# A transformer decoder layer on one core: mixture-of-experts stage regrouped into three phases with 512-column steps, and its end in halves

## The edit

The 72 units become 36 steps of 512 columns in three phases. Phase one (8 steps) does half 0 of the first four experts, two hidden slices in one step; phase two (20 steps) does the other five experts for both halves at once, with matmuls of 512 columns; phase three (8 steps) does half 1 of the first four experts, the shared one last. TensorE is four steps ahead. The Gelu of a 512-column step in phase two is one instruction, and the high part is made right behind it on ScalarE, or by VectorE in every fourth step (every other one in phase three). VectorE makes every low part; GpSimd has none. All 18 weight chunks are split during the rounds, from three raw buffers instead of five; GpSimd also adds the output bias to the residual's base there, where a matmul did it. The b2 product is accumulated in the down bank of the shared expert. In the last rounds the transposed scores stand ahead of the values of the seventh block, and the last blocks of attention output are taken in another order. The final accumulation, transposition and store of half 1 are done in two pieces, the second store from ScalarE's queue. In the diff below, most removed lines are left out; they are in the kernel above.

```diff
-RAW = 5
+RAW = 3
-IN_STEPS = 15
-AHEAD = 6
-LAG = 4
+AHEAD = 4
+FIRST = 4
+SLOTS = 3
...
+        turns = ["att_t0", "out_w0", "x1_t0", "q0", "o7", "att2_t1", "wo1", "x2_t1", "gate1", "comb_t1", "fin0"]
         turn_no = {what: k for k, what in enumerate(turns)}
         def full(what):
             return turn_no[what] + 1
...
+        groups = [(o, 0, 1) for o in range(FIRST)] + [(o, 0, 2) for o in range(FIRST, EX)] \
+            + [(o, 1, 1) for o in list(range(1, FIRST)) + [0]]
+        steps = [(g, hc) for g in range(len(groups)) for hc in range(0, HC, 3 - groups[g][2])]
+        last_step = {g: k for k, (g, hc) in enumerate(steps)}
+        TOTAL = len(steps)
+        SECOND = 2 * FIRST
+        THIRD = SECOND + HC * (EX - FIRST)
+        FINAL = len(groups) - 1
+        def by_vector(s):
+            return s % 4 == 0 if s < SECOND else s % HC == 0 if s < THIRD else s % 2 == 1
+        def v_highs(s):
+            return sum(by_vector(k) for k in range(s + 1))
+        def gelus(s):
+            return sum(3 - groups[g][2] for g, hc in steps[:s + 1])
+        def down_bank(g):
+            return bank[(4, 5, 7)[g % 3]]
+        chunks = {1: (0,), 2: (1,), 3: (2,), 4: (3,), 5: (4, 5), 6: (6,), 7: (7, 8), 8: (9,), 9: (10, 11), 10: (12,),
+                  11: (13, 14), 12: (15,), 13: (16,), 14: (17,)}
...
+                if r == 4:
+                    pool.wait_ge(turn_full, full("x1_t0"))
+                    pool.wait_ge(a_full, a_no["x1_t1"] + 1)
+                    pool.tensor_tensor(x1[:, :, :], x1[:, :, :], rw("bo").unsqueeze(1).broadcast_to([P, NT, P]), ALU.add)\
+                        .then_inc(base_ready, 1)
...
                 if r == 14:
                     router_exp(0)
...
+                for k, m in enumerate(mine):
+                    if m % 2 and k:
                         weights_high(m)
                     weights_low(m)
...
+            inv_sqrt(4, 2)
+            router_exp(1)
...
+            def hidden(s):
+                g, hc = steps[s]
+                o, b, n = groups[g]
+                act.wait_ge(up_ready, s + 1)
+                if s >= 4:
+                    act.wait_ge(low_ready, s - 3)
+                for k in range(3 - n):
+                    w = n * S
+                    at_ = COL["b1"][0] + order[o] * HC + hc + k
+                    act.activation(hs(s)[:, k * w:(k + 1) * w], bank[s % 4][:, k * w:(k + 1) * w], ACT.Gelu,
+                                   bias=col[:, at_:at_ + 1]).then_inc(gelu_done, 1)
+            def hidden_high(s):
+                if by_vector(s):
+                    return
+                act.wait_ge(gelu_done, gelus(s))
+                if s >= SLOTS:
+                    act.wait_ge(down_done, s - SLOTS + 1)
+                act.activation(h_high[:, s % SLOTS, :], hs(s), ACT.Copy).then_inc(high_by_a, 1)
             def take_values(i):
                 exps(r, 1)
                 if r in a_after_t1:
                     other(a_after_t1[r])
...
+                for m in chunks.get(r, ()):
                     if m % 2 == 0:
                         weights_high(m)
...
+            for s in range(TOTAL):
+                if s == 2:
+                    act.wait_ge(pv_ready, STEPS)
+                hidden(s)
+                if s == 2:
+                    act.wait_ge(turn_full, full("att2_t1"))
+                    act.activation(att2_t[:, :], turn[:, 0:S], ACT.Identity, bias=bv_col[:, :]).then_inc(turn_free, 1)
+                hidden_high(s)
+                if s == 0:
+                    take_values(STEPS - 1)
+                if s == 1:
+                    act.wait_ge(comb0_full, 1)
+                    act.activation(comb_t[0:EX, :], bank[7][0:EX, 0:S], ACT.Copy).then_inc(comb0_free, 1)
+                if s == 5:
+                    act.wait_ge(turn_full, full("x2_t1"))
+                    take_x2(1, turn[:, 0:S], turn_free)
+                if s == SECOND + 2 + AHEAD:
+                    act.wait_ge(comb_stored, 16)
+                    act.wait_ge(down_done, last_step[0] + 1)
+                    take("comb_t1", comb_t[0:EX, :], turn[0:EX, 0:S])
+            act.wait_ge(fin_ready, 3)
...
-                if r >= 2:
+                if 2 <= r < LAST - 2:
                     values(r // 2 - 1, 2 * (r % 2))
+                if r == LAST - 1:
+                    values(STEPS - 2, 1)
                 scores_t(r, 1)
                 if r + 2 < LAST:
                     scores(r + 2, 1)
...
+                if r in v_after_t1 and r < LAST - 1:
                     for_vector(v_after_t1[r])
                 if r in a_after_t1:
                     for_scalar(a_after_t1[r])
-                if r >= 2:
+                if 2 <= r < LAST - 2:
                     values(r // 2 - 1, 2 * (r % 2) + 1)
...
+                if r == LAST - 2:
+                    values(STEPS - 2, 0)
+            values(STEPS - 2, 2)
+            values(STEPS - 2, 3)
+            def up(s):
+                g, hc = steps[s]
+                o, b, n = groups[g]
+                if s >= 4:
+                    pe.wait_ge(gelu_done, gelus(s - 4))
+                if s < THIRD:
                     pe.wait_ge(wl_ready, 2 * o + 1)
...
+                if s in (0, SECOND):
+                    pe.wait_ge(x2l_ready, s // SECOND + 1)
+                for i in range(3 - n):
+                    w = slice((hc + i) * P, (hc + i + 1) * P)
+                    cols = slice(i * n * S, (i + 1) * n * S)
+                    for k, (lhs, rhs) in enumerate(((w_high, x2h), (w_high, x2l), (w_low, x2h))):
+                        mm = pe.matmul(bank[s % 4][:, cols], lhs[2 * o][:, w],
+                                       rhs[:, b:b + n, :].rearrange("p b n -> p (b n)"), start=(k == 0), stop=(k == 2))
                 mm.then_inc(up_ready, 1)
...
+            def down(s):
+                g, hc = steps[s]
+                o, b, n = groups[g]
+                if s < THIRD:
                     pe.wait_ge(wl_ready, 2 * o + 2)
...
+                if hc == 0 and g >= 3:
+                    pe.wait_ge(mul_done, g - 2)
+                wait_high(s)
+                width = n * S
+                for lhs, rhs in ((w_high, h_high), (w_low, h_high), (w_high, h_low)):
+                    if rhs is h_low:
+                        pe.wait_ge(low_ready, s + 1)
+                    for i in range(3 - n):
+                        end = rhs is h_low and i == 2 - n
+                        mm = pe.matmul(down_bank(g)[:, 0:width], lhs[2 * o + 1][:, (hc + i) * P:(hc + i + 1) * P],
+                                       rhs[:, s % SLOTS, i * width:(i + 1) * width],
+                                       start=(hc == 0 and i == 0 and lhs is w_high and rhs is h_high),
+                                       stop=(end and s == last_step[g] and o > 0), skip_group_check=(o == 0))
+                if s in (last_step[0], last_step[FINAL]):
+                    pe.wait_ge(in_b2, 16)
+                    pe.wait_ge(comb0_free, 1)
+                    if g:
+                        pe.wait_ge(turn_free, full("comb_t1"))
+                    mm = pe.matmul(down_bank(g)[:, 0:S], b2r[:, :], comb_t[0:EX, :], start=False, stop=True,
+                                   skip_group_check=True)
                 mm.then_inc(down_done, 1)
...
+            def turn_last():
                 for q in range(QT):
...
+                    pe.wait_ge(acc_done, len(groups) + q)
+                    pe.transpose(bank[q][:, 0:P], acc[:, 1, q * P:(q + 1) * P], ident).then_inc(fin_full, 1)
...
+            pe.wait_ge(v_free, max(k for k in v_no.values() if k % 3 == 0) + 1)
+            up(0)
+            for_vector(v_after_t1[LAST - 1])
+            for k in range(KT):
+                values(STEPS - 1, k)
             pe.wait_ge(v_free, len(v_tiles))
...
+            pe.wait_ge(comb_ready, 1)
+            for q in range(QT):
+                mm = pe.transpose(bank[7][0:EX, q * P:(q + 1) * P], comb[:, q, :], ident)
+            mm.then_inc(comb0_full, 1)
+            up(1)
+            turn_other("o7")
             pe.wait_ge(a_free, len(a_tiles))
             up(2)
...
+            up(3)
+            turn_other("att2_t1")
+            between = {0: "wo1", 2: "x2_t1", 4: "gate1", SECOND + 2: "comb_t1", THIRD + 3: "fin0"}
+            for s in range(TOTAL):
+                if steps[s][0] == 2 and s == last_step[1] + 1:
+                    pe.wait_ge(comb0_free, 1)
+                down(s)
+                if s in between:
+                    turn_other(between[s])
+                if s + AHEAD < TOTAL:
+                    up(s + AHEAD)
+            turn_last()
...
+            acc_no = [0]
+            def accumulate(g):
+                o, b, n = groups[g]
+                e = order[o]
+                both_ = slice(b, b + n)
+                dve.wait_ge(down_done, last_step[g] + 1)
+                src = down_bank(g)[:, 0:n * S].rearrange("p (b n) -> p b n", b=n)
+                if g == 0:
```

(129 more changed lines are left out.)

199 lines of the change are left out of this document (35 added, 164 removed).

## What the kernel has to compute

```python
x = layernorm(x + self_attention(x))      # over a sequence of 2 (the batch axis), 16 heads per token, with relative positions
x = layernorm(x + cross_attention(x, ctx, mask))     # 16 heads of 8, softmax over 512 keys
xf = x.reshape(-1, 128)
logits = xf @ gate_w + gate_b
top_w, top_i = top_k(logits, 2)
gw = softmax(top_w)
combine = (gw[:, :, None] * one_hot(top_i, 8)).sum(axis=1)
out = 0
for e in range(8):
    h = gelu(xf @ w1[e] + b1[e])
    out = out + combine[:, e:e + 1] * (h @ w2[e] + b2[e])
shared = gelu(xf @ ws1 + bs1) @ ws2 + bs2
return layernorm((out + shared).reshape(x.shape))
```

## Where the time went without the edit

| | |
|---|---|
| median of 3 runs | 166.97 us (166.76 to 167.16) |
| the profiled execution | 166.38 us, span 164.5 us |
| granted TensorE clock, mean | 0.981 of full speed |
| TensorE (PE) busy | 145.1 us, 88% |
| VectorE (DVE) busy | 130.0 us, 79% |
| ScalarE (ACT) busy | 108.9 us, 66% |
| GpSimd (POOL) busy | 80.5 us, 49% |

### Profiler output for the unedited kernel

How to read it: one execution, slowest core, us unless ns; L and a number is a source line. 1 busy time by engine, 2 the same in 40 slices (tenths; PEclk the granted TensorE clock), 3 DMA queues, 4 the chain that set the end, 5 groups by cost and what they waited for, 6 DMA issues and landing times.

```text
span 164.5 us, 3893 instructions
## 1 busy us (share of the span) xinstructions
PE 145.1 (88%) x1271; PEld 96.7 (59%) x1272; DVE 130.0 (79%) x373; ACT 108.9 (66%) x247; POOL 80.5 (49%) x130
## 2 busy tenths in 40 slices
PE   6995989888989999999999899977894999999940
PEld 5363677333432333334333599867893999899920
DVE  6598668999588878887969159898989558899972
ACT  3136777667676876868587998945672688688700
POOL 7067101125783546464547445878453356436521
PEclk9999999999999999999999999999999599999996
DMA  5960434950123332222222015000000440100001
GB/s 159 240 266 0 191 105 139 230 186 14 56 66 79 85 92 73 64 68 64 64 68 64 4 56 203 2 4 0 0 0 0 102 159 4 32 4 0 0 0 32
DMA packets 7188, 12.23 MB, mean 74 GB/s; under 512 B 809, under 2 KB 2946, under 8 KB 7170
## 3 DMA queue, kind: packets, MB, share of 16 engines
q1 hardware_dynamic: 7170, 12.00, 24.0%
HBM read 10.93 MB, written 1.06 MB: 73 GB/s over the span
## 4 chain that ended last, share of the span: by engine, by line
PE 44%; DVE 23%; issue 15%; POOL 7%; ACT 5%; DMA 3%; POOLq 1%; SPq 0%; DVEq 0%; ACTq 0%
PE bank L924 9%; PE bank L939 8%; PE bank L819 5%; DVE region_j L1139 5%; DVE h_parts L1270 4%; PE bank L801 3%; PE bank L807 3%; DMA row<-rows 3%; PE bank L781 3%; PE bank L663 2%; PE bank L683 2%; DVE region_m L1261 2%; PE bank L676 2%; DVE region_p L1036 2%; POOL h_parts L442 1%
## 5 line engine op out<-in xcount | busy, mean ns | idle before, releaser
L1139 DVE CUSTOM_DVE_ANT_0 region_j<-bank,mbias 128x512 bf16<-128x512 f32 x64 | 41.5, 688 | 10.1 <-PE bank L781 9.4
L573 ACT ACTIVATE region_p<-bank 128x512 f32<-128x512 f32 x64 | 34.8, 600 | 15.1 <-PE bank L807 14.8
L939 PE MATMUL bank<-h_parts,split 128*128 128x256 f32 x216 | 38.8, 290 | 1.0 <-POOL h_parts L442 0.9
L924 PE MATMUL bank<-x_parts,split 128*128 128x256 f32 x216 | 38.8, 292 | 0.0
L939 PEld LDWEIGHTS bank<-h_parts,split 128*128 128x128 f32 x216 | 31.9, 197 | 1.9 <-POOL h_parts L442 1.5
L924 PEld LDWEIGHTS bank<-x_parts,split 128*128 128x128 f32 x216 | 31.4, 196 | 1.1 <-issue 0.8
L397 POOL TENSOR_TENSOR split<-raw,split 128x512 fp32r<-128x512 f32 x18 | 23.2, 1290 | 2.7 <-ACT split L491 2.5
L617 ACT ACTIVATE region_p<-bank,col 128x256 f32<-128x256 f32 x36 | 16.7, 466 | 7.6 <-PE bank L924 7.4
L442 POOL TENSOR_TENSOR h_parts<-region_m,h_parts 128x256 fp32r<-128x256 f32 x18 | 14.1, 782 | 14.6 <-DVE h_parts L1270 14.6
L819 PE MATMUL bank<-region_p,vx 128*16 128x256 f32 x256 | 19.4, 384 | 0.4 <-ACT region_x L510 0.3
L405 POOL CAST qx<-rowmax 128x4 bf16<-128x4 f32 x16 | 3.3, 207 | 33.4 <-DVE rowmax L1139 33.4
(11 more groups left out here) (147 smaller groups left out, 238.7 us busy)
## 6 DMA issues: line engine op xcount, KB each, us to landing
raw<-w SPq DMA_DIRECT2D x18, 256.0 KB, 2.7
region_p<-weights SPq DMA_DIRECT2D x8, 256.0 KB, 3.9
heads<-region_p SPq DMA_DIRECT2D x1, 768.0 KB, 3.3
kx<-heads SPq DMA_DIRECT2D x12, 64.0 KB
region_p<-ctx_w SPq DMA_DIRECT2D x1, 640.0 KB, 6.3
kx<-heads SPq DMA_DIRECT2D x12, 48.0 KB
region_m<-mask SPq DMA_DIRECT2D x1, 512.0 KB, 7.6
region_x<-x_t_w SPq DMA_DIRECT2D x1, 320.0 KB, 3.0
```

What stands on the lines that cost most here:

```text
L573: act.activation(pt[:, (2 * r + s) % (2 * GH), 512 * j:512 * j + 512], a_bank(("T", r, j, s))[:, :], ACT.Exp, scale=HEAD_SCALE).then_inc(a ...
L924: mm = pe.matmul(bank[u % 4][:, 0:S], lhs[2 * o][:, w], rhs[:, b, :], start=(k == 0), stop=(k == 2))
L939: mm = pe.matmul(down_bank(n)[:, 0:S], lhs[2 * o + 1][:, w], rhs[:, u % 4, :], start=(hc == 0 and k == 0), stop=(hc == HC - 1 and k == 2))
L1139: dve.tensor_tensor_reduce(junk[:, n % 4, :], v_bank(("S", r, q, s))[:, :], mbias[:, q, :], 1.0, LOWEST, ALU.add, ALU.max, rowmax[:, 2 * b ...
```

## Timing with the edit

New time over old: 0.956, so faster.

| | before | after |
|---|---|---|
| median of 4 runs | 166.87 us (166.13 to 167.16) | 158.44 us (157.97 to 159.87) |
| ratio | | 0.956, 95% interval 0.951 to 0.962 |
| the profiled execution | 166.38 us, span 164.5 | 157.97 us, span 156.1 |
| first up product of the experts | 90.41 us | 89.85 us |
| first down product to the end of the last one | 95.81 to 158.32: 62.5 us | 96.00 to 149.84: 53.8 us |

The account below looks back on a forecast made before the run. The prediction took the expert stage, with TensorE as its floor, to bound the kernel from about 95 us on. Stage minus 7, tail minus 0.7 and attention plus 0.7 took 167.0 to 160.0 us, range 156.5 to 164.0.

Parts of the forecast that it names:

- The stage, expected at minus 7: Expert stage, from about 95 us on: expected 56 us instead of 63, with 3 to 4 us of waits still left.
- The mechanism named: Expert stage: 7.7 us lost as the second half's residual, norm and router queue on VectorE, whose casts slow beside busy GpSimd.
- The sum for TensorE: Expert stage: 49.5 us of TensorE products, 2 us of transposes and 3 to 4 us of waits, expected as 56 us.
- The waits, the cause named: Expert stage: 7.7 us lost before; 3 to 4 us of waits still left for the second half's norm and router.
- VectorE was sized too high: Expert stage, VectorE: 36 x 0.69 low parts, 11 x 0.35 high parts, 14 accumulation, 9 norms, router and rest: 52 us.
- That GpSimd's low parts slow VectorE down: Expert stage: a 256-column cast averages 412 ns beside a busy GpSimd, whose low parts leave the stage.
- TensorE's floor: Expert stage: TensorE needs 49.5 us after the change, as 20 steps load half the weights; 51.8 us before.
- The tail, expected at minus 0.7: Last product's low part to the variance, 3.27 us: loses a multiplication and overlaps halves, minus 0.7 us.
- The attention, expected at plus 0.7: Under the attention: three more weight chunks, about 2 us of GpSimd each, and a bias addition move there, plus 0.7 us.
- the strongest way to slower: GpSimd's late row maxima hold attention scores back a microsecond in most rounds, VectorE starves TensorE in experts: 169 us; slower 0.05.

## Looking back

### Why the prediction was right, and where its steps were off

The forecast was 160.0 us from 167.0, in a range of 156.5 to 164.0, and 158.44 us was measured. The main cause of the outcome: in the expert stage TensorE waited less for VectorE, ScalarE and GpSimd, and kept its full clock. From the first down product to the last it idled 5.0 us before and 2.0 us after (from 104 to 131 us alone 4.5 and 0.6), and the clock, granted at a mean of 0.94 in those 27 us before, was 1.00 after (1.5 us in the chain's pieces: three products took 0.64 instead of 0.36 us). The stage went from 62.5 to 53.8 us, and nothing else moved by more than about 0.8 us.

So 4.5 of the 8.7 us are waits and the clock. Of the rest, 1.4 us are the products of 512 columns, and 0.7 us a shift of the mark: TensorE makes 24 up products of 256 columns ahead of the first down product instead of 18. About 2 us are left, for the small products (26 in the stage before, 19 after) and for what a wait costs beyond its idle time; these were not told apart.

**The stage, expected at minus 7, was minus 8.7 us.** The mechanism named, VectorE's queue and GpSimd beside it, holds for the kernel before: with GpSimd's low parts cut to 8 of 256 columns it took 161.6 us, and its stage was 5.0 us shorter; with TensorE's small products for the second half moved too, to where their inputs are ready, the stage was 7.1 us shorter and TensorE idled 0.4 us in it. In both profiles the dip of the clock was missing from the stage, so 1.5 us of either number is the clock. The mechanism does not hold alone for the changed kernel: with 18 of the 36 low parts back on GpSimd it took 159.7 us, 1.2 more. One thing that protects it is the distance between a step's up and down product, 5.8 us of products with four steps ahead. With three steps, 4.3 us as before the change, and with VectorE's accumulations one step earlier, the changed kernel took 2.6 us more from the first up product to the last down product; one wait of TensorE, while VectorE waited for the DMA of the router's weights, was 1.7 us long instead of 0.6. And the low parts on VectorE alone, without steps of 512 columns, gave only 164.6 us, as VectorE was then busy 12.3 of 13 us from 112 to 125 us. So no one part carries the gain. That fewer and longer instructions make the room on VectorE fits these runs, but the halved count was not tried by itself.

**The sum for TensorE missed in three terms.** The 56 us of the stage were 49.5 us of up and down products, 2 of transposes, 3 to 4 of waits, and a little over. The products needed 50.4 us, but 2.9 of them stand ahead of the first down product, outside the stage, so 47.5 lie in it. The idle time was 2.0 us and not 3 to 4. The 4.3 us that are left went to small products and to what a wait costs beyond its idle time, more than the 2. The waits, the cause named, were thus put too high by 1 to 2 us.

**VectorE was sized too high.** The sum was 52 us for the stage; from 96 to 150 us VectorE was busy 42.7. The terms for the low parts (0.69 us) were right, 0.689 measured; a 512-column cast took 0.42 instead of 0.35. Too much was put down for accumulation, norms and router: 23 us, where some 13 us are left when the low parts and the casts are taken off. The page *VectorE: DVE Perf Modes* of the Trainium skill, section "The TRN2 errata", gives (N + 151)/0.96 ns for an addition of two float32 tensors and has the fixed term paid once per instruction: 691 ns at 512 columns and, as an estimate by the same formula, 424 ns at 256. The trace agrees: additions of 256 columns took 0.42 us and subtractions of 512 columns 689 ns where GpSimd was silent.

**That GpSimd's low parts slow VectorE down was right.** The 256-column cast on VectorE, at a mean of 412 to 466 ns in the groups of the kernel before, fell to 287 ns in one group once GpSimd made no low parts (340 ns in the other, with one cast of 1.23 us). Of the 36 casts before, 27 took 0.28 to 0.29 us, eight 0.81 to 0.84, and one 1.38. The sum of it over all its instructions is large: with GpSimd's low parts cut short, VectorE ran the same instructions of the stage in 43.3 us of busy time instead of 53.8. That is the picture that *SBUF — State Buffer*, section "Who interferes with whom", of the Trainium skill draws: the two engines share a pair of ports, held for a whole instruction.

**TensorE's floor was set too low, and the wide products gave nothing.** 49.5 us were counted; 16 x 1.44 + 20 x 1.37 = 50.4 us were needed, since three products of 512 columns take 0.68 to 0.69 us, not the 0.66 that this count implies. The 1.4 us that this is less than before did not show in the time: with every product of 256 columns, one half behind the other, the kernel took 157.8 us (ratio 0.952, 0.942 to 0.962), no more than the change (0.956, 0.951 to 0.962), and its stage was 52.5 us against 53.8. In the middle phase both halves need the router's weights; VectorE waited 2.4 us for that DMA and TensorE then for the low part.

**The tail, expected at minus 0.7, gave nothing: 6.2 before, 6.3 after.** The last expert's multiplication is gone (0.42 us), but on VectorE the multiplication and the addition of the expert before it now stand in its place: they end at 150.63 us and the first half of the last addition starts at 150.74. The b2 product, new behind the last down product, ends before that, at 150.46. And the clock was granted at 0.54 in the last 6.1 us (0.78 in the last 6.2 us before), behind 1.0 us of short waits of TensorE from 146 us on, and the two final transpositions took 0.69 instead of 0.44 us. The store in two halves gave 0.2 us at the most: from the end of VectorE's last instruction to the end of the span it is 2.0 us instead of 2.2. The timeline of the changed kernel:

```profile
149.34 0.50 PE L973 MATMUL bank<-h_parts,split 128*128 128x256 f32 x2 [0.19 <-DVE h_parts L1332]
...
149.75 0.42 DVE L1298 TENSOR_TENSOR region_j<-bank,region_p 128x256 f32<-128x256 f32 x1
...
149.77 0.69 PE L982 MATMUL bank<-region_t,b2r 9*128 9x256 f32 x2
150.21 0.42 DVE L1314 TENSOR_TENSOR region_m<-region_j,region_m 128x256 f32<-128x256 f32 x1
...
150.74 0.49 DVE L1291 TENSOR_TENSOR region_m<-bank,region_m 128x128 f32<-128x128 f32 x2
...
151.09 0.69 PE L990 MATMUL bank<-col,region_m 128*128 128x128 f32 x2 [0.62 <-DVE region_m L1291]
```

**The attention, expected at plus 0.7, cost nothing.** The experts' first up product came 0.6 us earlier, and that much was there at 14 us already (13.89 against 14.45 us for the same product of the start; with half of the low parts put back on GpSimd it stood at 14.83, so this is scatter between executions). From that product to the experts' first up product both kernels took 75.96 us: GpSimd split 18 chunks there instead of 15 without holding the rounds back, and the strongest way to slower, GpSimd's row maxima late in most rounds, did not show.

### What to carry to other kernels

When a pipeline of three engines feeds TensorE, look at two things together: how full the busiest feeder is where other serial work falls into its queue, and how many microseconds of products lie between a step's first and second product. Here three steps instead of four cost 2.6 us though VectorE was busy only 8.4 of the 13 us from 112 to 125 us: it was not full but waiting, 2.6 us for one DMA; with long instructions and four steps ahead it mattered only 1.2 us who computes half of the low parts. And try each half of a regrouping alone: its most laborious part, the phase with 512-column products, was worth nothing. When a stage is measured between two marks, count the work ahead of the first one too: the deeper look ahead moved 0.7 us of products out of this one.

### What the runs showed of the hardware

- Three float32r products of 512 columns took 0.68 us, six of 256 columns 0.72: only 0.04 us for halving the weight loads, which run beside the products.
- Executions of one kernel scatter more than many of the effects looked for: the kernel before took 164.5 to 167.9 us on one chip and 165.4 to 169.0 on the other. The three profiled executions on the second have a dip of the clock near 18 us, and their first up product comes 1.2 to 2.5 us later than those of the same arrangement on the first.
- In the kernel before, the clock dips in the stage, to 0.50 from 128 to 131 us, behind four waits of TensorE of 0.9, 1.3, 0.5 and 1.8 us since 110 us. With those waits gone or shorter the dip was missing, and it was still there where waits of 0.8 and 2.2 us stood (the low parts all on VectorE). With three steps ahead one wait of 1.7 us stood alone and no dip followed.
